# Attention kernel on one core: stage order of the first sample and head-group output of the last sample

**Profile.** How to read it: one execution, slowest core, us unless ns; L and a number is a source line. 1 busy time by engine, 2 the same in 40 slices (tenths; PEclk the granted TensorE clock), 3 DMA queues, 4 the chain that set the end, 5 groups by cost and what they waited for, 6 DMA issues and landing times.

```text
span 776.4 us, 17717 instructions
## 1 busy us (share of the span) xinstructions
PE 751.3 (97%) x5970; PEld 641.2 (83%) x5970; DVE 587.2 (76%) x1011; ACT 517.6 (67%) x870; POOL 366.0 (47%) x366
## 2 busy tenths in 40 slices
PE   3899999999999999999999999999999999999997
PEld 3788898888888888888888889888888988888874
DVE  7567787877879687777968788786887878778675
ACT  4594857668586766867667585776758577685831
POOL 6636445444545454455454445544544455445401
PEclk9789999999999999999999999999999999999999
DMA  7350422324131342513224152322414133240320
GB/s 251 96 123 30 120 58 83 74 69 122 56 95 42 90 101 65 126 56 87 50 75 116 56 128 63 82 55 69 122 56 113 56 91 69 69 122 30 73 67 28
DMA packets 33285, 64.68 MB, mean 83 GB/s; under 512 B 7009, under 2 KB 8689, under 8 KB 31217
## 3 DMA queue, kind: packets, MB, share of 16 engines
q1 hardware_dynamic: 33264, 64.41, 30.5%
HBM read 21.90 MB, written 8.40 MB: 39 GB/s over the span
## 4 chain that ended last, share of the span: by engine, by line
PE 93%; DVE 3%; DMA 1%; issue 1%; ACT 1%; POOL 1%; SPq 1%; POOLq 0%; ACTq 0%; DVEq 0%
PE C L878 24%; PE D L878 23%; PE E L878 11%; PE ST L1033 8%; PE PV L1057 7%; PE ST L998 5%; PE D L998 3%; PE PV L1067 3%; PE PV L931 2%; PE D L887 2%; PE C L956 2%; PE PV L1012 1%; DVE mx L773 1%; DMA xin<-x 1%; DMA qst<-qst 0%
## 5 line engine op out<-in xcount | busy, mean ns | idle before, releaser
L416 POOL TENSOR_TENSOR pts<-pt 128x256 f32<-128x256 f32 x240 | 174.9, 742 | 217.0 <-ACT pt L513 142.8
L513 ACT ACTIVATE pt<-ST 128x512 f32<-128x512 f32 x248 | 138.9, 587 | 105.8 <-PE ST L1033 105.8
L729 DVE RECIPROCAL rec<-PV 128x256 f32<-128x256 f32 x62 | 109.0, 1758 | 25.8 <-PE PV L1067 22.2
L773 DVE TENSOR_REDUCE mx<-ST 128x2 f32<-128x512 f32 x160 | 106.7, 683 | 12.6 <-PE ST L998 10.7
L878 PE MATMUL C<-wv,cs 128*128 128x512 f32 x384 | 109.2, 395 | 0.0
L878 PE MATMUL D<-cs,wk 128*128 128x256 f32 x768 | 102.6, 283 | 0.0
L878 PE MATMUL D<-xs,wq 128*128 128x256 f32 x768 | 100.8, 281 | 0.0
L878 PE MATMUL E<-wo,os_ 128*128 128x512 f32 x360 | 99.7, 399 | 0.2 <-DVE res L793 0.2
L878 PEld LDWEIGHTS D<-cs,wk 128*128 128x128 f32 x768 | 96.6, 191 | 0.3
L1033 PE MATMUL ST<-qst,kst 99*128 99x256 f32 x496 | 96.5, 292 | 0.0
L878 PEld LDWEIGHTS D<-xs,wq 128*128 128x128 f32 x768 | 95.0, 188 | 0.0
(11 more groups left out here) (119 smaller groups left out, 1187.0 us busy)
## 6 DMA issues: line engine op xcount, KB each, us to landing
cin<-ctx SPq DMA_DIRECT2D x16, 512.0 KB, 3.5
xin<-x SPq DMA_DIRECT2D x16, 512.0 KB, 4.4
kst<-ks SPq DMA_DIRECT2D x128, 64.0 KB
kst<-kst SPq DMA_DIRECT2D x32, 256.0 KB
qst<-gp SPq DMA_DIRECT2D x128, 64.0 KB
qst<-qst SPq DMA_DIRECT2D x32, 256.0 KB
out<-res SPq DMA_DIRECT2D x15, 512.0 KB, 3.0
pt<-wkT SPq DMA_DIRECT2D x1, 1024.0 KB, 7.3
```

Source lines behind the costliest of these rows:

```text
L416: pool.tensor_tensor(pts[:, k % 4, :], pt[:, k % 8, 0:C], pt[:, k % 8, C:2 * C], ALU.add).then_inc(pts_done[0], 1)
L513: act.activation(pt[:, k % 8, :], TB[k % len(TB)][:, :], ACT.Exp, scale=SCALE).then_inc(exp_done[0], 1)
L729: dve.reciprocal(rec[:, :], src[:, C:2 * C]).then_inc(rec_done[0], 1)
L773: dve.tensor_reduce(mx[:, :, n], SB[n][:, :].rearrange("p (a s) -> p a s", a=2), AX.X, ALU.max).then_inc(max_done[0], 1)
```

**Starting point.**

- time, median of 3 runs: 779.75 us (777.76 to 781.2)
- span of the profiled execution, first to last instruction: 776.4 us
- mean granted TensorE clock in it: 0.985
- TensorE busy: 751.3 us, 97%
- VectorE, ScalarE, GpSimd busy: 587.2, 517.6, 366.0 us
- 0 to 10 us, 10 to 20, 20 to 30: TensorE busy: 1.31 us, 6.50 us, 6.97 us
- 50 to 60 us: TensorE busy: 8.42 us
- 766 to 770 us: TensorE busy: 2.19 us

**Computes.**

```python
# 16 samples; x and ctx are [256 channels, 512]
theta, phi, g = theta_w @ x + theta_b, phi_w @ ctx + phi_b, g_w @ ctx + g_b
W  = theta.T @ phi / 512
wy = w_w @ (W @ g.T).T + w_b
x1 = batch_norm(wy, bn_gamma, bn_beta, bn_mean, bn_var) + x
a  = layer_norm(ctx, ln_gamma, ln_beta)
Q, K, V = x1 @ Wq.T, a @ Wk.T, a @ Wv.T              # 16 heads of width 32
out = softmax(Q @ K.T / sqrt(32) + mask) @ V         # per head
result = x1 + tanh(gate) * (out @ Wo.T)
```

**Patch.** In the setup, the remainder of the first context moves from VectorE to GpSimd, the memset of the query stack from GpSimd to VectorE, and phi and g are rounded before the batch-norm vectors. TensorE transposes the normalised context before theta. In the first turn TensorE lays the K products between M, A and wy, and 14 of the 24 matmuls of V go between the scores; the weight splits are divided differently among the engines and have a semaphore each. In the last turn the sums of the exponentials have a bank of their own and are computed ahead of the values; normalising, rounding, remainder and output product go by head group, and the last group's remainder is taken by VectorE. The scores' exponentials there rotate over three banks instead of four. The middle turns issue the same work. Renamed semaphores and small helper edits are cut from the diff.

```diff
             pool.memset(kst[RQ:P, :, :].bitcast(F32), -1.0).then_inc(stack_set[0], 1)
             pool.wait_ge(stack_set[0], 1)
+            c_low(0)
             make_rstd(0)
             x_low(0)
             pool.wait_ge(setup_bn[0], 1)
             pool.tensor_tensor(bn_tmp[:, :], bn_scale[:, :], neg_half[:, :], ALU.pow).then_inc(setup_g[0], 1)
-            pool.wait_ge(setup_g[0], 1)
-
-            pool.memset(qst[RQ:P, :, :].bitcast(F32), 1.0).then_inc(qst_set[0], 1)
-            pool.wait_ge(qst_set[0], 1)
...
+            def wk_low_upper():
+
+                pool.wait_ge(w_high[0], CUT[0])
+                pool.tensor_tensor(wk[:, 1, 2:KN, :], stage[0][0][2][:, 2:KN, :], wk[:, 0, 2:KN, :].bitcast(F32),
+                                   ALU.subtract).then_inc(wk_low[0], 1)
...
                 if cb is None:
-                    cut_low(0)
-                    cut_low(2)
+                    wk_low_upper()
+                    cut_low(1, wq_low)
+                    cut_low(2, wv_low)
+                elif nb is None:
+                    for g in range(G - 1):
+                        last_out_low(g)
                 else:
-                    for k in range(H if nb is not None else 0):
+                    for k in range(H):
...
             def turn(cb, nb, pb):
-                TB = ST if nb is not None else ST + DB
+                TB = ST if nb is not None else ST + DB[:1]
...
                 exp(3)
-                if projects:
+                if projects and not attends:
+                    cut_high(1)
                     k_high(0)
-                if attends and projects:
+                    cut_high(2)
+                    x1T_high(0)
+                    x1T_high(1)
+                    k_high(1)
+                    for j in range(4):
+                        k_move(0, j)
+                if projects and attends:
+                    k_high(0)
...
                     k_high(1)
-                if projects:
                     x1T_high(0)
                     x1T_high(1)
-                if projects and not attends:
-                    k_high(1)
                 for k in range(8, 12):
                     exp(k)
-                    if projects:
+                    if projects and attends:
...
-                if pb is not None and cb is None:
-                    c_high(pb)
                 if projects:
                     values(0)
-                if pb is not None and cb is not None:
+                if pb is not None:
                     c_high(pb)
...
+            dve.memset(qst[RQ:P, :, :].bitcast(F32), 1.0).then_inc(qst_set[0], 1)
             stats(0)
...
-            after(dve, cH_done, 0, 1)
-            dve.tensor_tensor(cs[:, 1, :], cin[:, :, :].rearrange("p k n -> p (k n)"),
-                              cs[:, 0, :].bitcast(F32), ALU.subtract).then_inc(cL_done[0], 1)
...
+            phi_g_high(0, 0)
+            phi_g_high(0, 1)
             dve.wait_ge(setup_g[0], 1)
             dve.tensor_tensor(bn_scale[:, :], bn_tmp[:, :], vec[:, V_GAM:V_GAM + KC], ALU.mult).then_inc(setup_bn[0], 1)
...
-            phi_g_high(0, 0)
-            phi_g_high(0, 1)
+            dve.wait_ge(w_high[0], CUT[0])
+            dve.tensor_tensor(wk[:, 1, 0:2, :], stage[0][0][2][:, 0:2, :], wk[:, 0, 0:2, :].bitcast(F32),
+                              ALU.subtract).then_inc(wk_low[0], 1)
...
-            theta_low(0)
             dve.wait_ge(gate_done[0], 1)
+            a_low(0)
...
+                def last_attended(g):
+                    if g == 0:
+                        after(dve, oL_done, cb, 0)
+                        after(dve, O_full, cb, 0)
+                    dve.wait_ge(last_sum_full[0], g + 1)
+                    after(dve, o32_done, cb, g)
+                    dve.reciprocal(rec[:, :], DB[1][:, 0:C]).then_inc(rec_done[0], 1)
+                    after(dve, PV_full, cb, g + 1)
+                    after(dve, rec_done, cb, g + 1)
+                    dve.tensor_tensor(o32[:, g, :], (PV, EB)[g % 2][:, 0:C], rec[:, :], ALU.mult).then_inc(o32_done[0], 1)
+                    after(dve, o32_done, cb, g + 1)
+                    dve.tensor_copy(os_[:, 0, g, :], o32[:, g, :]).then_inc(oH_done[0], 1)
+                    if g == G - 1:
+                        after(dve, oH_done, cb, G)
+                        dve.tensor_tensor(os_[:, 1, g, :], o32[:, g, :], os_[:, 0, g, :].bitcast(F32),
+                                          ALU.subtract).then_inc(last_oL_done[0], 1)
...
+                    if cb is None:
+                        theta_low(nb)
...
-                if cb is None:
-                    a_low(nb)
-
-                    dve.wait_ge(w_high[0], CUT[1])
-                    dve.tensor_tensor(wq[:, 1, :, :], stage[1][0][2], wq[:, 0, :, :].bitcast(F32),
-                                      ALU.subtract).then_inc(wq_low[0], 1)
+                if projects:
+                    k_low(0)
                 if projects and not attends:
                     sum_x1()
-                if projects:
-                    k_low(0)
...
                     attended(3)
+                if not projects:
+                    for g in range(G):
+                        last_attended(g)
...
             pe.wait_ge(small_low[0], 1)
             phi_g(0, 0, None)
             phi_g(0, 1, None)
+            pe.wait_ge(const_done[0], 3)
+            a_transposed(0, None)
             pe.wait_ge(small_low[0], 2)
             theta(0)
-            pe.wait_ge(const_done[0], 3)
             pe.wait_ge(ww_scaled[0], 2)
             for k in range(KC):
                 last = pe.transpose(EB[:, k * P:(k + 1) * P], s_ww[:, k, :], ident[:, :])
             last.then_inc(wwT_full[0], 1)
-            a_transposed(0, None)
...
-                AB = [PV] if nb is not None else [PV, EB]
-                ATTEND_AT = [5, 9, 13] if nb is not None else [7, 11, 15]
+                TB = ST if nb is not None else ST + DB[:1]
+                ATTEND_AT = [5, 9, 13]
...
+                def last_sums(g):
+                    after(pe, exp_done, cb, 4 * g + 4)
+
+                    after(pe, rec_done, cb, g)
+                    if g == 0:
+                        after(pe, max_done, cb, H)
+                    for s in range(2):
+                        for j in range(4):
+                            last = pe.matmul(DB[1][DH * j:DH * j + DH, 0:C], ones[:, :],
+                                             pt[:, (g % 2) * 4 + j, s * C:(s + 1) * C], start=(s == 0), stop=(s == 1))
+                    last.then_inc(last_sum_full[0], 1)
+
+                def last_attend(g):
+                    if g == 0:
+                        after(pe, V_done, cb, 2)
+
+                        after(pe, mL_done, cb, 2)
+                    elif g == 1:
+
+                        after(pe, out_done, cb, 0)
                     else:
-                        after(pe, pts_done, cb, 4 * g + 4)
+                        after(pe, o32_done, cb, g - 1)
+                    for s in range(2):
                         for j in range(4):
-                            last = pe.matmul(dst[DH * j:DH * j + DH, C:2 * C], ones[:, :], pts[:, j, :],
-                                             start=True, stop=True)
+                            h = 4 * g + j
+                            last = pe.matmul((PV, EB)[g % 2][DH * j:DH * j + DH, 0:C], vt[:, s, DH * h:DH * h + DH],
+                                             pt[:, (g % 2) * 4 + j, s * C:(s + 1) * C], start=(s == 0), stop=(s == 1))
                     last.then_inc(PV_full[0], 1)
+
+                def last_output(g):
+                    if g < G - 1:
+                        after(pe, oL_done, cb, g + 1)
+                    else:
+                        pe.wait_ge(last_oL_done[0], 1)
+                    for i in range(KC):
+                        last = product(CB[i][:, :], KN, lambda a, k: os_[:, a, k, i * P:(i + 1) * P],
+                                       lambda b, k: wo[:, b, k, :], only=range(3 * g, 3 * g + 3))
+                        if g == G - 1:
+                            last.then_inc(O_full[0], 1)
...
                 for k in range(H):
                     scores_t(k)
-                    if attends and k in ATTEND_AT:
+                    if attends and projects and k in ATTEND_AT:
                         attend(ATTEND_AT.index(k))
+                    if not projects and k in (6, 10, 14):
+                        last_sums((k - 6) // 4)
+                    if not projects and k in (7, 11, 15):
+                        last_attend((k - 7) // 4)
+                    if not projects and k == 13:
+                        last_output(0)
                     if projects and attends:
                         if k == 1:
                 if not attends:
                     m_product()
+                    k_tile(0)
                     a_product()
+                    k_tile(1)
                     w_y()
-                    k_tile(0)
-                    k_tile(1)
```

(120 more changed lines are left out.)

**Outcome.** Change in run time: +0.69%.

The kernel became slower: 784.33 us, median of 12 runs, beside 778.6 us for the kernel before, a ratio of 1.0069 (95% interval 1.005 to 1.0088). The profiled execution spans 783.1 us instead of 776.4 us.

A forecast was written before the change was run, and what follows sets the result against it. The prediction took the middle turns as bound by TensorE, 97% busy, so only the two ends could move the time: 779.75 - 4.5 (start) - 3.5 (end) = 771.75 us. It predicted 771.7 us, range 767.5 to 776 us.

The forecast's parts named there:

- V fills the waits between scores, and the 4.5 us survive into the second turn: First turn: scores follow Q, V no longer precedes them in full, and Q's 4.5 us gain lasts into the second turn.
- 4.5 us for Q's end: Start: first K product near 22 us instead of 29.55 us; of the 7.5 us, 4.5 us counted for Q's end.
- The first sample's phi and g, forecast 1 us earlier: Start of the chain: phi and g, which waited 8.69 us for a VectorE remainder, should start about 1 us earlier.
- Theta's wait for the scalings of x: Start: theta's 3.50 us wait behind two scalings should vanish, so theta starts about 3.5 us earlier.
- the way to the slower side: GpSimd's splits hold Q back, inserted output products delay last exponentials; both ends lose about 1 us, about 781 us; slower 0.04.
- 3.5 us at the end: Last turn: six matmuls remain after the last remainder; about 2.6 us gained on the product, 0.8 us on the remainder.

**Why the prediction was wrong.**

The prediction was 771.7 us, faster by 8 us; the kernel took 784.33 us beside 778.6 us and was 0.7% slower. The main cause is the place of the first sample's V, the value projection. With 14 of its 24 matmuls between the scores, its last matmul ended at 54.6 us instead of 49.0 us, and the rounding of the next sample's context, which overwrites the buffer that V reads, waited for it: 54.68 us instead of 49.67 us. TensorE's list then stood at the next sample's phi and g, and the second turn began 4.4 us late. Putting V back into one block, with all else of the change left, moved the second turn's start from 70.61 us to 65.95 us and the time to 777.58 us, 0.9977 of before (0.9949 to 1.0005). Of the 6.75 us by which that is below the change, about 4.7 us are V's place and the rest is mostly the last turn, which met the full clock in that profile. The clock doesn't explain the loss at the start: from Q's first matmul to the second turn the granted clock was 0.88 before and after the change and TensorE was busy for 25.7 and 25.6 us, but the stretch took 28.65 us before and 33.29 us after.

- "V fills the waits between scores, and the 4.5 us survive into the second turn" is the step that failed. The first half is true, the scores did begin 1.4 us earlier. But the prediction asked only what V waits for, and not what waits for V. ScalarE was idle for 4.75 us behind it, and the lateness spread: ScalarE's rounding of wo came later, GpSimd's remainder of wo moved onto VectorE's cast of the next phi and g, and the cast took 4.17 us instead of 1.26 us. V's place costs 4.6 us from Q's start on: 2.6 us up to the start of the next phi and g, through the late buffer, and 2.0 us from there to the second turn's M product, through this overlap. With wo split ahead of the context the cast took 0.43 us and the second stretch was 2.3 us shorter, but phi and g began 0.8 us later, behind GpSimd's work on wo, and the second turn came only 1.5 us forward. No run gave the context a second buffer; that part rests on the trace, where the end of V releases the rounding, and on the kernel, where the rounding waits for V.

- "4.5 us for Q's end", from phi, g, theta and K starting earlier, was right that K's wait shrinks and wrong on the size: K began 6.0 us earlier, Q only 0.2 us. Between them the cast of M, on the way to wy and x1, was held for 3.92 us by GpSimd's remainder of wq, which the change had moved there, and TensorE, busy for 6.06 of the 10 us, was granted 0.59 of its clock from 20 to 30 us. With wq's remainder on VectorE the cast took 0.23 us and Q began 2.3 us earlier, so this one move took half of the term. The start of the chain fell short too. The first sample's phi and g, forecast 1 us earlier, began 0.8 us later, as VectorE first did the moved memset and then stood beside GpSimd's remainder of the context. Theta's wait for the scalings of x came back one step later: TensorE's next transposes waited 2.94 us for them. No run undid these two. The prediction did name GpSimd's new splits and their overlap with VectorE, as the way to the slower side, and priced it at about 1 us at each end.

- "3.5 us at the end", from having only six output matmuls left behind the last remainder, failed too. After the last remainder only six matmuls were needed, but the groups' products were queued behind the last sums and values: 18 of them, 4.47 us at the full clock, ran at the end, although the second group's operand was ready 5 us before. The rest was left to the clock. In six profiles the new last turn took 21.5 us in three, where the granted clock stayed full, 23.0 us in one, where it fell to half for 3.4 us near the first group's sums, and 24.4 and 24.5 us in two, where it did so for 6.8 us; in two profiles the old order took 23.0 and 23.2 us, with the lower clock in its last product. The last turn changed alone measured 0.9985 of before (0.9959 to 1.0011). So the new order is 1.5 us shorter than the old one as measured where its clock holds, and 1.5 us longer where it doesn't. Most of that is the clock: the old order's last twelve output matmuls took 4.44 us, and the twelve before them 3.07 us at the full clock, so at a full clock the old order would have taken about 21.6 us (an estimate from these rows), as long as the new one. That something in the new order brings the clock down isn't shown.

- With V in one block and wq's remainder on VectorE, the change took 776.43 us beside 778.57 us, 0.9967 (0.9949 to 0.9985). The reordering of the start had a gain in it, of about 2.8 us at the second turn's start; two of its parts hid it.

**What to carry to other kernels.**

When work is moved later to fill a gap, list who waits for its end, buffer reuse above all, and follow that chain to the next place where the bottleneck engine's list names it. When elementwise work moves between VectorE and GpSimd, lay both engines' instructions on one time axis and look at which short instruction of the other falls inside the long one; its cost is the rest of the long one, not its own length. An output that is cut into parts can gain only if the parts are also issued as their inputs arrive (no run here tried that).

**What the runs showed of the hardware.**

In the first 80 us before and after the change, VectorE's casts and scalings of whole rows from SBUF to SBUF, and its additions and subtractions of two SBUF operands, did not share with a GpSimd subtraction that had begun before them: they ended only when that one had ended, within 0.5 us of it. The same cast of 128x128 took 0.23 us with GpSimd idle and 3.92 us beside the remainder of wq (23.04 to 27.77 us; the cast ended at 27.84 us); the cast of 128x512 took 0.43 us alone and 4.17 us beside the remainder of wo (end 65.98 us, cast 66.27 us). It shows as a long duration and not as a wait, so the list of waits doesn't name it. VectorE's instructions that read PSUM passed: one on M's bank took 0.29 us inside the same 4.73 us. So did the statistics over the context, though they read SBUF: in the kernel before they took 1.29 us beside GpSimd's memset (from 4.19 us; the memset ended at 5.04 us) and 1.27 us with GpSimd idle (from 41.94 us). A scaling of one element per partition took 0.14 us inside a GpSimd subtraction (from 9.36 us). The Trainium skill's page "SBUF — State Buffer", section "SBUF: two separate sides", says that the pair of ports that VectorE and GpSimd share is "an exclusive lock, not a bandwidth split", held for the whole instruction; these traces agree, with the durations above.

Identical work at the end of the kernel took 21.5 us with the granted clock full and 24.5 us with it at half for 6.8 us. Over all runs of the change the times spread from 781.87 to 786.93 us with mean granted clocks from 0.989 to 0.980, so effects of 1 to 2 us here need many runs, or a stretch of the trace that ends before the clock differs.
